# Expert gathers in tiles of 128 neighbouring slots instead of one gather per pair of experts

## The chip, the cores and the metric

The kernel runs on one core of one Trainium2 chip. The metric is the device time of one execution in microseconds (us). Before the change the median of three runs is 798.98 us (797.65 to 806.09). TensorE is called PE here, VectorE DVE, ScalarE ACT, GpSimd POOL; SP only issues DMA transfers.

## The reference, cut to what matters

Four sequences of 512 tokens with 256 features go through four blocks, each with a layer norm ahead of it and a residual around it: a token mixer, a mixture of experts, a retention block, and the same mixture of experts again. Everything is float32. The change touches the mixture of experts alone, which runs twice (layer 0 and layer 1 below):

```
scores = sigmoid(x @ gate_w);  6 of 64 experts per token, 4 of 8 groups;  weights normed, times 2.5
order  = argsort(flat_e);  pos = place of a token in its expert's list
valid  = pos < CAP                      # CAP = 48: an expert takes its first 48 tokens
buf[e, slot] = x[token]                 # 64 experts x 48 slots x 256
h   = silu(buf @ w_gate[e]) * (buf @ w_up[e])        # 256 -> 96
out = h @ w_down[e]                                  # 96 -> 256
y[token] += weight * out[e, slot];  y += shared expert(x)
```

## The kernel before, in words

All 2048 tokens' normed rows lie in device memory as `zrows`, 320 numbers a token: 256 features and the 64 routing weights. Each expert keeps its first 48 tokens. This list (`firsts`, 64 experts x 48) is made on DVE; a number in it is N minus the token, and 0 where a slot is empty.

**Slots and pairs.** Two experts make a pair, 32 pairs in a layer. A pair fills a 128-row tile: expert 0 in rows 0 to 47, expert 1 in rows 64 to 111. `slot_rows` (L1430) spreads the list to that layout (L1432, into `spread`), PE turns it with a one-hot product (L946) so that slots are partitions and pairs columns, and DVE makes the indices: `src_idx` and `src_ring` for gathers, `dst_idx` for scatters. An empty or unused slot has a token number past the end; a gather skips such a row, and a scatter sends it to a spare row.

**The stage.** The pairs go in four turns of eight (RING = 8). For each pair POOL issues two indirect DMAs: a gather of 112 rows of `zrows` into `xg` (L487), and a scatter that adds 112 rows of `slot_out` to `acc` in device memory (L493). Eight gathers go out first. Then POOL walks through the pairs (`turn_step`, L498): for pair k it waits until the pair's output stands in `slot_out`, issues the gather of pair k + 8 into the slot that has come free, waits until the scatter two before has landed, and issues the scatter. The last turn has scatters alone.

**PE, ACT and DVE** follow the pairs in steps (`pair_steps`, L445), written out so that a step does four things for four neighbouring pairs: `rows` of pair k (two 128x128 transposes, L967, and ACT's copy of them to `xgT`, L689), `gate_up` of pair k - 1 (four products, two per expert, L978, and ACT's Silu, L694), `hidden` of pair k - 2 (DVE multiplies gate, up and routing weight, L1473, PE turns that, L986, ACT copies it, L698), and `down` of pair k - 3 (L994; DVE copies it out, L1485). The routing weight is read from column 256 + expert of the gathered row, since slots are partitions there too.

**Weights** come over SP's queue: eight places for pairs; a pair's next load (384 KB and 192 KB) goes out when the pair before it in that place has been through `down` (`stream_pairs`). The first pairs and the last turn have places of their own, filled ahead.

**Before the stage** the shared expert runs on the same engines. Its last part is `shared_turn` of sequence 3 (L861), `shared_down` of 2 and 3 (L824), ACT's copy (L606) and a DMA from ACT's queue into `acc`; the first `hidden` of the pairs waits for that DMA, since the same place holds the output slots. PE does the one-hot product L946 ahead of `shared_turn` of sequence 3. **After the stage** the next block loads `acc`, once every scatter has landed.

## Time and profile before

| | |
|---|---|
| median of three runs | 798.98 us |
| the profiled execution's own time | 801.58 us |
| its span in the trace | 799.6 us |
| busy: PE, DVE, ACT, POOL | 631.2, 477.5, 280.7, 246.1 us |
| gathers on POOL (L487) | 64, 64.4 us busy |
| scatters on POOL (L493) | 64, 94.9 us busy |
| mean granted clock of PE | 0.902 of full speed |

Busy time is an instruction's time on its engine; a POOL row for an indirect DMA is the time in which POOL prepares and issues it, and the transfer comes after it. "Idle before" is the time in which the engine stood still ahead of an instruction, and the arrow names what ended it; "issue" there means that nothing in the profile was waited for. A granted clock of 1.00 is 2.4 GHz, and 0.50 is 1.2 GHz.

### The profile page before, as it was taken

The page shows a single profiled execution, that of the slowest core. Times are in us where ns is not written, and L with a number is a line of the kernel's source. Part 1 is how long each engine was busy: PE and PEld are TensorE (multiplying, and loading weights), DVE is VectorE, ACT ScalarE, POOL GpSimd, SP SyncE. Part 2 cuts the span into 40 slices and gives each one's busy share as a digit, 9 for nine tenths or more (in the row PEclk, how much of TensorE's full clock was granted, in tenths as well). Part 3 has the DMA queues.
Part 4 walks back from the last instruction along what each step waited for, and adds up shares of the span by engine and source line. Part 5 has one row for each costly group of instructions (what it writes and reads, how often), then busy time and mean ns, then how long its engine had stood idle before and what let it go on. Part 6 is the DMA issues. An engine that isn't in the chain of part 4 may idle for free.

```text
span 799.6 us, 11019 instructions
## 1 busy us (share of the span) xinstructions
PE 631.2 (79%) x3188; PEld 402.7 (50%) x3188; DVE 477.5 (60%) x1467; ACT 280.7 (35%) x577; POOL 246.1 (31%) x190
## 2 busy tenths in 40 slices
PE   2779989989998777964699999999996868897600
PEld 1345846647587533431247666576665754343200
DVE  5353788888867443433654668867948883334306
ACT  1445164263425532320043354333442534223200
POOL 0103002003002467885122302302211126778720
PEclk9979999999999998798699999978998979659955
DMA  9991100100189669644790004100005744894469
GB/s 311 375 320 59 54 0 33 52 34 0 54 332 334 196 139 230 128 60 51 249 303 1 27 27 139 47 5 33 20 35 188 257 141 128 197 237 65 63 182 366
DMA packets 68364, 109.34 MB, mean 137 GB/s; under 512 B 7368, under 2 KB 46775, under 8 KB 67808
## 3 DMA queue, kind: packets, MB, share of 16 engines
q1 hardware_dynamic: 51392, 88.11, 32.9%
q0 software_dynamic: 11264, 12.31, 10.3%
q10 hardware_dynamic: 5664, 8.39, 2.9%
q8 instruction: 20, 0.33, 0.2%
q14 instruction: 24, 0.20, 0.1%
HBM read 77.35 MB, written 35.65 MB: 141 GB/s over the span
## 4 chain that ended last, share of the span: by engine, by line
PE 38%; DVE 22%; DMA 14%; issue 10%; DVEq 7%; POOL 3%; ACT 3%; ACTq 0%; POOLq 0%; SPq 0%
PE bank L824 10%; DMA acc<-arena,dst_ring 8%; PE bank L816 7%; PE bank L1004 7%; DMA arena<-zrows,src_ring 3%; PE bank L978 3%; PE bank L1117 2%; DMA arena<-acc 2%; DVE firsts L1287 2%; DVEq L1291 2%; POOL arena L487 2%; PE bank L1113 1%; PE bank L1090 1%; PE bank L994 1%; POOL acc L493 1%
## 5 line engine op out<-in xcount | busy, mean ns | idle before, releaser
L824 PE MATMUL bank<-wregion,arena 128*128 128x256 f32 x512 | 115.2, 384 | 2.7 <-DVE arena L1374 2.7
L816 PE MATMUL bank<-arena,wregion 128*128 128x512 f32 x224 | 103.2, 615 | 7.8 <-DVE arena L1193 4.5
L824 PEld LDWEIGHTS bank<-wregion,arena 128*128 128x128 f32 x512 | 97.6, 192 | 19.9 <-DVE arena L1374 3.5
L1473 DVE SCALAR_TENSOR_TENSOR arena<-arena,bank 64x96 f32<-64x96 f32 x128 | 40.1, 313 | 112.7 <-ACT arena L694 95.4
L493 POOL DMA_INDIRECT acc<-arena,dst_ring x64 | 94.9, 1482 | 33.9 <-issue 18.5
L1004 PE MATMUL bank<-wregion,arena 128*128 128x512 f32 x192 | 90.2, 616 | 5.4 <-ACT arena L774 2.8
L487 POOL DMA_INDIRECT arena<-zrows,src_ring x64 | 64.4, 1007 | 35.6 <-issue 21.9
L816 PEld LDWEIGHTS bank<-arena,wregion 128*128 128x128 f32 x224 | 43.1, 197 | 60.7 <-issue 48.8
L1004 PEld LDWEIGHTS bank<-wregion,arena 128*128 128x128 f32 x192 | 36.0, 196 | 47.6 <-issue 39.0
L967 PE MATMUL bank<-ident_s,arena 128*128 128x128 f32 x128 | 30.9, 328 | 35.6 <-DMA arena<-zrows,src_ring 33.2
L553 POOL TENSOR_TENSOR arena<-arena 128x512 f32<-128x512 f32 x16 | 21.1, 1321 | 117.7 <-ACT arena L773 117.7
L689 ACT ACTIVATE arena<-bank 128x256 f32<-128x256 f32 x64 | 24.6, 384 | 83.2 <-PE bank L967 82.9
L967 PEld LDWEIGHTS bank<-ident_s,arena 128*128 128x128 f32 x128 | 14.3, 156 | 65.0 <-issue 64.9
L1496 DVE TENSOR_TENSOR arena<-arena 128x512 f32<-128x512 f32 (+1 forms) x21 | 19.2, 920 | 38.9 <-DMA arena<-acc 36.0
L978 PE MATMUL bank<-wgu_ring,arena 128*64 128x192 f32 x304 | 41.9, 408 | 0.0
L546 POOL TENSOR_TENSOR arena<-arena 128x512 f32<-128x512 f32 x16 | 20.3, 1270 | 65.5 <-DVE arena L1562 65.5
L1287 DVE MAX8 firsts<-key 64x8 f32<-64x560 f32 x48 | 35.2, 734 | 3.1
L483 POOL TENSOR_TENSOR arena<-arena 128x1024 f32<-128x1024 f32 x3 | 5.8, 1926 | 101.2 <-ACT arena L630 101.2
L1117 PEld LDWEIGHTS bank<-arena 128*128 128x128 f32 x256 | 35.2, 204 | 2.1
L1117 PE MATMUL bank<-arena 128*128 128x64 f32 x256 | 34.3, 283 | 0.0
L1485 DVE COPY arena<-bank 128x256 f32<-128x256 f32 x64 | 27.2, 425 | 7.2 <-PE bank L994 5.6
L994 PE MATMUL bank<-wdn_ring,arena 96*64 96x256 f32 x152 | 30.3, 484 | 0.0
(192 smaller groups left out, 1083.5 us busy)
## 6 DMA issues: line engine op xcount, KB each, us to landing
wgu_ring<-w_gu SPq DMA_DIRECT2D x38, 384.0 KB, 4.3
arena<-w_gu SPq DMA_DIRECT2D x26, 384.0 KB, 7.3
acc<-zero SPq DMA_DIRECT2D x4, 2304.0 KB, 16.7
arena<-acc SPq DMA_DIRECT2D x18, 512.0 KB, 6.9
wdn_ring<-w_down SPq DMA_DIRECT2D x38, 192.0 KB, 5.8
zrows<-zW SPq DMA_DIRECT2D x8, 640.0 KB, 3.6
arena<-w_down SPq DMA_DIRECT2D x26, 192.0 KB, 4.9
acc<-ybuf SPq DMA_DIRECT2D x8, 512.0 KB, 3.0
```

What stands on the lines that cost most here:

```text
L487: pool.indirect_dma_start(xg[0:USED, k, :], None, zrows[:, :], bass.IndirectOffsetOnAxis(ap=src_ring[0:USED, k:k + 1], axis=0), bounds_che ...
L493: pool.indirect_dma_start(a[:, :], bass.IndirectOffsetOnAxis(ap=dst_ring[0:USED, k:k + 1], axis=0), slot_out[0:USED, k, :], None, bounds_c ...
L816: last = pe.matmul(bank[:, dst + m, :], w[:, kb, at + m * P:at + (m + 1) * P], src[:, kb, :], start=(kb == 0), stop=(kb == KB - 1))
L824: last = pe.matmul(bank[:, dst + s // 2, (s % 2) * D:(s % 2 + 1) * D], lhs(s, kb), w[:, kb, :], start=(kb == 0), stop=(kb == blocks_in - 1))
L967: last = pe.transpose(bank[:, j % 2, kb * P:(kb + 1) * P], xg[:, slot, kb * P:(kb + 1) * P], ident_s[:])
L978: last = pe.matmul(bank[e * SLOT:(e + 1) * SLOT, 2 + j % 2, 0:2 * F], xgT[:, j % 2, kb, e * SLOT:(e + 1) * SLOT], wgu[:, c:c + 2 * F], sta ...
L994: last = pe.matmul(bank[e * SLOT:(e + 1) * SLOT, 6 + j % 2, 0:D], h2T[0:F, j % 2, e * SLOT:(e + 1) * SLOT], wdn[:, e * D:(e + 1) * D], sta ...
L1004: last = pe.matmul(bank[:, at, :], wT[:, kb, s * P:(s + 1) * P], w[:, kb, :], start=(kb == 0), stop=(kb == KB - 1))
L1117: last = pe.matmul(bank[:, 4 + s % 2, h * DV:(h + 1) * DV], smT[:, s % 2, r, m, :], vtok[:, s, h * DV:(h + 1) * DV], start=(s == 0), stop= ...
L1287: dve.max(top, key[:])
L1473: last = dve.scalar_tensor_tensor(out=h2[rows, j % 2, :], in0=sg2[rows, j % 2, :], scalar=w, in1=bank[rows, 2 + j % 2, F:2 * F], op0=ALU.m ...
L1485: dve.tensor_copy(slot_out[:, slot, :], bank[:, 6 + j % 2, 0:D]).then_inc(S["out_ready"], 1)
```

## The change

- A turn's eight pairs have 8 x 96 = 768 slots, which are now cut into six tiles of 128 neighbouring slots with no gap (TILES = 6). A gather fetches one tile, 128 rows. There are 24 gathers in a layer in place of 32, and three for every four pairs; the step of every fourth pair has none.
- PE turns a tile with three transposes: two 128x128 ones of the features and one of the 64 routing weights. ACT copies 128x384 of it into a strip `xgT` of 16 + 384 columns that holds three tiles. A pair is 112 columns of that strip: 16 columns of no meaning, then 48 and 48.
- The second expert's products have 48 rows in place of 64. The routing weights come to the slots' rows by one small product more for each pair (112x2), and DVE reads them from PSUM.
- The index work has two layouts now: a wide one for gathers (64x384, three one-hot products) and one for scatters (64x96, one product as before). Gathers' indices are written without the step over `tokf`.
- In `hidden`, `down` and the copies 112 rows are handled in place of 128.

```diff
+TILES = RING * 2 * CAP // P
+WIDE = TILES // 2 * P
+PAD = SLOT - CAP
...
-        xg = take(RING, ROW)
+        xg = take(TILES, ROW)
-        xgT = take(2, KB, P)
+        xgT = take(KB + 1, PAD + WIDE)
...
+        PAIR_ROWS = (0, 0, SLOT), (1, SLOT, USED)
+        def tiles_to(turn, layer, j):
+            return turn * TILES + (layer * TURNS * TILES + j // 4 * 3 + min(j % 4, 2) + 1)
...                                                       # POOL
-                            if not last:
-                                gather(k)
+                            if not last and k % 4 < 3:
+                                gather(k // 4 * 3 + k % 4)
...
-                for k in range(RING):
-                    gather(k)
+                for t in range(TILES):
+                    gather(t)
...                                                       # ACT
-                    act.wait_ge(S["xt_done"], n)
-                    act.activation(xgT[:, j % 2], bank[:, j % 2, 0:KB * P].rearrange("p (k m) -> p k m", k=KB),
+                    if j % 4 == 3:
+                        return
+                    t = j // 4 * 3 + j % 4
+                    act.wait_ge(S["xt_done"], tiles_to(turn, layer, j))
+                    act.activation(xgT[:, :, PAD + t % 3 * P:PAD + (t % 3 + 1) * P],
+                                   bank[:, t % 2, 0:(KB + 1) * P].rearrange("p (k m) -> p k m", k=KB + 1),
...                                                       # PE
-                pe.wait_ge(S["spread_ready"], layer + 1)
-                pe.matmul(bank[:, TOK_BANK, 0:PAIRS], spread[:], pairsel_s[:], start=True, stop=True).then_inc(S["tok_done"], 1)
+                pe.wait_ge(S["spread_ready"], layer * 2 + 1)
+                for u in range(WIDE // P):
+                    last = pe.matmul(bank[:, TOK_BANK, u * GROUPS:(u + 1) * GROUPS], wide_spread[:, u * P:(u + 1) * P],
+                                     marks_s[:, 2 + GROUPS:2 + 2 * GROUPS], start=True, stop=True)
+                last.then_inc(S["tok_done"], 1)
+                pe.wait_ge(S["spread_ready"], layer * 2 + 2)
+                pe.matmul(bank[:, SLOT_BANK, 0:PAIRS], pair_spread, pairsel_s[:], start=True, stop=True)\
+                    .then_inc(S["tok_done"], 1)
...
-                    pe.wait_ge(gathered[slot], turn * 16 + 16 * (layer * TURNS + 1 + j // RING))
+                    if j % 4 == 3:
+                        return
+                    t = j // 4 * 3 + j % 4
+                    pe.wait_ge(gathered[t], turn * 16 + 16 * (layer * TURNS + 1))
+                    pe.transpose(bank[0:E, t % 2, KB * P:(KB + 1) * P], xg[:, t, D:ROW], ident_s[:])\
+                      .then_inc(S["xt_done"], 1)
...
+                    at = j % 4 * 2 * CAP
+                            pe.matmul(bank[lo:hi, 2 + j % 2, 0:2 * F], xgT[:, kb, at + lo:at + hi],
+                                      wgu[:, c:c + 2 * F], start=(kb == 0), stop=(kb == KB - 1))
+                    pe.matmul(bank[0:USED, 2 + j % 2, 2 * F:2 * F + 2], xgT[0:E, KB, at:at + USED],
+                              ident_s[0:E, bass.ds(turn * (2 * RING) + 2 * j, 2)], start=True, stop=True)\
+                      .then_inc(S["gu_done"], 1)
...                                                       # DVE
+                spread_out(wide_spread.rearrange("e (n c) -> e n c", n=GROUPS), GROUPS, marks_s[:, 2:2 + GROUPS, None])\
+                    .then_inc(S["spread_ready"], 1)
+                dve.wait_ge(S["tok_done"], layer * 2 + 1)
+                dve.tensor_scalar(src_ring[:].rearrange("p (g u) -> p g u", g=2), wide[:, 0:2], -1.0, float(N),
+                                  ALU.mult, ALU.add).then_inc(S["src_ready"], 1)
-                        w = xg[rows, slot, bass.ds(turn * (2 * RING) + (D + 2 * j + e), 1)]
+                                                        scalar=bank[lo:hi, 2 + j % 2, 2 * F + e:2 * F + e + 1],
```

Three places where the order of instructions moves.

POOL at the beginning of a layer's pairs, before: the first eight gathers and the first two pairs of the walk (the first pair's gather stands with the eight, as the ninth). 4352x256 is the scatter's target.

```order
L487 DMA arena<-zrows,src_ring 112x320 x9
L493 DMA acc<-arena,dst_ring 4352x256
L487 DMA arena<-zrows,src_ring 112x320
L493 DMA acc<-arena,dst_ring 4352x256
L487 DMA arena<-zrows,src_ring 112x320
```

From there gather and scatter alternate up to the last turn, which has eight scatters.

The same place on POOL now, six gathers and the first four pairs:

```order
L497 DMA arena<-zrows,src_ring 128x320 x7
L503 DMA acc<-arena,dst_ring 4352x256
L497 DMA arena<-zrows,src_ring 128x320
L503 DMA acc<-arena,dst_ring 4352x256
L497 DMA arena<-zrows,src_ring 128x320
L503 DMA acc<-arena,dst_ring 4352x256 x2
L497 DMA arena<-zrows,src_ring 128x320
```

The third and the fourth pair's scatters now stand back to back; this repeats every four pairs.

PE ahead of the pairs, before: the end of the shared expert (L861, L824) with the one-hot product of the indices (L946).

```order
L861 MATMUL bank<-ident_s,sh_halves 96x128 x4
L824 MATMUL bank<-wsd_s,arena 128x256 x4
L946 MATMUL bank<-pairsel_s,spread 128x32
L861 MATMUL bank<-ident_s,zT 96x128 x4
L824 MATMUL bank<-wsd_s,arena 128x256 x8
```

One product of the indices stands between the shared expert's third and fourth sequence.

The same place on PE now (L876 is `shared_turn`, L839 `shared_down`):

```order
L876 MATMUL bank<-ident_s,sh_halves 96x128 x4
L839 MATMUL bank<-wsd_s,arena 128x256 x4
L962 MATMUL bank<-marks_s,key 128x8 x3
L966 MATMUL bank<-pairsel_s,key 128x32
L876 MATMUL bank<-ident_s,zT 96x128 x4
L839 MATMUL bank<-wsd_s,arena 128x256 x8
```

Four products of the indices now stand ahead of the fourth sequence, the last of them behind a second wait for DVE.

DVE in `slot_rows`, before, up to the indices of the scatters:

```order
L1432 TENSOR_SCALAR spread<-firsts,parity_s 64x48 x2
L1434 TENSOR_SCALAR countdown_s<-countdown_s 64x512
L1435 MEMSET key 64x48
L1438 TENSOR_SCALAR tokf<-bank 128x32
L1440 CAST src_ring<-tokf 128x8
```

PE waits for L1432, and POOL's first gather for L1440.

DVE there now:

```order
L1459 TENSOR_TENSOR key<-firsts,marks_s 64x384
L1465 MEMSET key 64x128
L1459 TENSOR_TENSOR key<-firsts,marks_s 64x96
L1471 TENSOR_SCALAR src_ring<-bank 128x6
L1473 TENSOR_SCALAR src_idx<-bank 128x24
```

A wider spread stands ahead of PE's product, and one instruction in place of two behind it.

## Rows read from the trace of the kernel before

**Rows 1.** The page: POOL's busy tenths and PE's granted clock in 40 slices.
```profile
POOL 0103002003002467885122302302211126778720
PEclk9979999999999998798699999978998979659955
```

**Rows 2.** Windows of four pairs each (layer 0 from 281.7, layer 1 from 672.1).
```profile
core 0: us, PE busy (x) PEld busy (x) DVE busy (x) ACT busy (x) POOL busy (x), PEclk, DMA share, GB/s
...
294.20:308.10 13.90, 9.52 (x60) 4.53 (x60) 3.98 (x13) 3.58 (x12) 9.98 (x9) 0.88 0.90 223
308.10:321.80 13.70, 8.34 (x57) 4.08 (x55) 4.28 (x14) 3.06 (x10) 9.95 (x8) 0.89 0.94 240
...
334.20:346.60 12.40, 8.08 (x61) 3.95 (x61) 5.08 (x16) 3.57 (x12) 9.98 (x8) 1.00 0.41 59
...
684.60:699.00 14.40, 11.33 (x49) 5.03 (x51) 3.78 (x12) 2.92 (x10) 9.96 (x9) 0.60 0.82 207
699.00:712.00 13.00, 13.00 (x58) 5.46 (x54) 4.05 (x13) 3.44 (x12) 9.97 (x8) 0.50 0.97 239
```

**Rows 3.** Groups by line on POOL, 281.7 to 359.05 us (count, busy, mean ns, idle).
```profile
L493 POOL DMA_INDIRECT acc<-arena,dst_ring x25 | 37.2, 1488 | 10.4 <-issue 6.4 <-DMA acc<-arena,dst_ring 4.0
L487 POOL DMA_INDIRECT arena<-zrows,src_ring x24 | 24.2, 1007 | 10.4 <-issue 5.8 <-DVE arena L1485 4.6
```

**Rows 4.** Waits of PE, 281.7 to 359 us: us in total, times, longest.
```profile
PE bank L967 <- DMA arena<-zrows,src_ring: 18.8, 14, 2.5
```

**Rows 5.** Timeline of POOL, layer 0: start us, us, engine, line, [idle before].
```profile
343.53 1.01 POOL L487 DMA_INDIRECT arena<-zrows,src_ring  x1 [0.30 <-issue]
344.85 1.49 POOL L493 DMA_INDIRECT acc<-arena,dst_ring  x1 [0.30 <-issue]
...
357.26 1.49 POOL L493 DMA_INDIRECT acc<-arena,dst_ring  x1 [0.30 <-issue]
359.05 1.48 POOL L493 DMA_INDIRECT acc<-arena,dst_ring  x1 [0.30 <-issue]
361.69 1.46 POOL L493 DMA_INDIRECT acc<-arena,dst_ring  x1 [1.15 <-DMA acc<-arena,dst_ring]
```

**Rows 6.** DMA issues, 294 to 322 us: count, KB, median us to landing.
```profile
wgu_ring<-w_gu SPq DMA_DIRECT2D x8, 384.0 KB, 4.0
arena<-zrows,src_ring POOLq DMA_INDIRECT x9, 4.9
acc<-arena,dst_ring POOLq DMA_INDIRECT x8, 4.5
```

**Rows 7.** DMA issues, 322 to 345 us.
```profile
wgu_ring<-w_gu SPq DMA_DIRECT2D x1, 384.0 KB, 3.5
acc<-arena,dst_ring POOLq DMA_INDIRECT x8, 3.6
```

**Rows 8.** Timeline of all engines, where layer 1's pairs begin.
```profile
657.10 0.39 DVE L1432 TENSOR_SCALAR spread<-firsts,parity_s 64x48 f32<-64x48 f32 x2
657.61 0.29 PEld L946 LDWEIGHTS bank<-pairsel_s,spread 64*128 64x128 f32 x2 [0.46 <-issue]
657.94 0.39 PEld L861 LDWEIGHTS bank<-ident_s,zT 128*96 128x96 f32 x4
663.14 0.37 ACTq L609 DMA_DIRECT2D acc<-sh_halves  x1
667.08 1.31 DVE L1473 SCALAR_TENSOR_TENSOR arena<-arena,bank 64x96 f32<-64x96 f32 x4 [8.01 <-DMA acc<-sh_halves]
```

**Rows 9.** Timeline of all engines, a two-operand DVE instruction of 256 columns.
```profile
253.94 0.42 DVE L1258 TENSOR_TENSOR won<-sc,chosen 128x256 f32<-128x256 f32 x1
```

**Rows 10.** Timeline of PE, layer 1: the first product of `rows`, in neighbouring steps.
```profile
672.07 0.44 PE L967 MATMUL bank<-ident_s,arena 128*128 128x128 f32 x2
674.07 0.44 PE L967 MATMUL bank<-ident_s,arena 128*128 128x128 f32 x2
...
687.29 0.47 PE L967 MATMUL bank<-ident_s,arena 128*128 128x128 f32 x2 [3.16 <-DMA arena<-zrows,src_ring]
...
698.08 0.69 PE L967 MATMUL bank<-ident_s,arena 128*128 128x128 f32 x2
701.61 0.69 PE L967 MATMUL bank<-ident_s,arena 128*128 128x128 f32 x2
...
718.81 0.44 PE L967 MATMUL bank<-ident_s,arena 128*128 128x128 f32 x2
```

More of the change, by code:

```diff
@@ L141, in build @@
         wgu_last = take(RING, 2 * KB * 2 * F)
-        xg = take(RING, ROW)
-        pair_temps = take(2 * KB * P + 4 * F + 2 * P)
+        xg = take(TILES, ROW)
+        pair_temps = take((KB + 1) * (PAD + WIDE) + 4 * F + 2 * P)
         slot_out = take(RING, D)
@@ L198, in build @@
         bias_z = sb("bias_z", [P, SUB])
-        spread = sb("spread", [E, P])
+        wide_spread = key[:, CAP:CAP + WIDE]
+        pair_spread = key[:, CAP + WIDE:CAP + WIDE + P]
         tokf = sb("tokf", [P, PAIRS])
         empty = var
-        src_idx = sb("src_idx", [P, PAIRS], U32)
+        src_idx = sb("src_idx", [P, TURNS * TILES], U32)
         dst_idx = sb("dst_idx", [P, PAIRS], U32)
-        src_ring = sb("src_ring", [P, RING], U32)
+        src_ring = sb("src_ring", [P, TILES], U32)
         dst_ring = sb("dst_ring", [P, RING], U32)
@@ L223, in build @@
         wt_loaded = [sem(f"wt_loaded{k}") for k in range(RING)]
-        gathered = [sem(f"gathered{k}") for k in range(RING)]
+        gathered = [sem(f"gathered{t}") for t in range(TILES)]
         scattered = [sem(f"scattered{k}") for k in range(RING)]
@@ L233, in build @@
         KEY_BANKS = (6, 4, 6, 4)
-        TOK_BANK = 5
+        TOK_BANK, SLOT_BANK = 5, 4
         GATES, FIRST_GATES = ((0, 6), (1, 7), (2, 7), (3, 5)), ((2, 0), (3, 1), (0, 6), (1, 7))
@@ L973, in gate_up @@
                     pe.wait_ge(loaded, count)
-                    pe.wait_ge(S["xgT_ready"], n)
+                    pe.wait_ge(S["xgT_ready"], tiles_to(turn, layer, j))
+                    at = j % 4 * 2 * CAP
                     for kb in range(KB):
-                        for e in range(2):
+                        for e, lo, hi in PAIR_ROWS:
                             c = (e * KB + kb) * 2 * F
-                            last = pe.matmul(bank[e * SLOT:(e + 1) * SLOT, 2 + j % 2, 0:2 * F],
-                                             xgT[:, j % 2, kb, e * SLOT:(e + 1) * SLOT], wgu[:, c:c + 2 * F],
-                                             start=(kb == 0), stop=(kb == KB - 1))
-                    last.then_inc(S["gu_done"], 1)
+                            pe.matmul(bank[lo:hi, 2 + j % 2, 0:2 * F], xgT[:, kb, at + lo:at + hi],
[3 more added lines that the diff above has]
+                      .then_inc(S["gu_done"], 1)
                 def hidden(turn, j, slot, n):
@@ L992, in down @@
                     wgu, wdn, loaded, count = weights(turn, j, slot)
-                    for e in range(2):
-                        last = pe.matmul(bank[e * SLOT:(e + 1) * SLOT, 6 + j % 2, 0:D],
-                                         h2T[0:F, j % 2, e * SLOT:(e + 1) * SLOT], wdn[:, e * D:(e + 1) * D],
+                    for e, lo, hi in PAIR_ROWS:
+                        last = pe.matmul(bank[lo:hi, 6 + j % 2, 0:D], h2T[0:F, j % 2, lo:hi], wdn[:, e * D:(e + 1) * D],
                                          start=True, stop=True)
@@ L1454, in indices @@
                     first, last = (isinstance(turn, int) and turn == t for t in (0, TURNS - 1))
-                    for k in ks:
-                        if not first:
+                    if not first:
+                        for k in ks:
                             dve.wait_ge(scattered[k], turn * 16 + 16 * layer * TURNS)
-                        if not last:
-                            dve.wait_ge(gathered[k], turn * 16 + 16 * (layer * TURNS + 1))
+                    ts = range(half * TILES // 2, (half + 1) * TILES // 2)
+                    if not last:
+                        for t in ts:
+                            dve.wait_ge(gathered[t], turn * 16 + 16 * (layer * TURNS + 1))
                     dve.sem_inc(S["gated"], 1)
@@ L1469, in hidden @@
                     dve.sem_inc(S["gated"], 1)
-                    for e in range(2):
-                        rows = slice(e * SLOT, (e + 1) * SLOT)
-                        w = xg[rows, slot, bass.ds(turn * (2 * RING) + (D + 2 * j + e), 1)]
-                        last = dve.scalar_tensor_tensor(out=h2[rows, j % 2, :], in0=sg2[rows, j % 2, :], scalar=w,
-                                                        in1=bank[rows, 2 + j % 2, F:2 * F], op0=ALU.mult, op1=ALU.mult)
+                    for e, lo, hi in PAIR_ROWS:
+                        last = dve.scalar_tensor_tensor(out=h2[lo:hi, j % 2, :], in0=sg2[lo:hi, j % 2, :],
+                                                        scalar=bank[lo:hi, 2 + j % 2, 2 * F + e:2 * F + e + 1],
+                                                        in1=bank[lo:hi, 2 + j % 2, F:2 * F], op0=ALU.mult, op1=ALU.mult)
                     last.then_inc(S["h2_ready"], 1)
@@ L1651, in _ @@
             dve.memset(key[:, 0:CAP], 0.0)
-            dve.memset(spread[:], 0.0)
             dve.wait_ge(S["x0_loaded"], 16)
```

60 lines of the change are left out of this document (34 added, 26 removed).

## The prediction, written before the changed kernel was run

> **What bounds the kernel now.** The slices of the page come first [rows 1]: POOL is busy in two stretches, the two expert stages, and nearly idle elsewhere. The change touches these stretches alone, so the rest of the 799.6 us is taken as it is. Windows of four pairs inside the stages come next [rows 2]. In each of the twelve, POOL is busy for some 10.0 us. Eight of them last 12.40 to 12.50 us (one is shown); four, two in each layer, last 13.0 to 14.4 us. The line groups say what the missing 2.4 us are [rows 3]: in front of each gather and each scatter POOL stands 0.30 us in which it waits for nothing (the timeline shows it one by one [rows 5]). So POOL is full: a pair costs 1.01 + 1.49 + 2 x 0.30 = 3.10 us, and four cost 12.40, the window's own length. PE confirms it: in layer 0 its only wait is for gathers, 18.8 us in 14 waits [rows 4], while its own work takes 2.00 us a pair at the full clock [rows 10]. POOL's issue time sets the pace, not bytes and not PE.
>
> The four long windows are another matter. DMA share is 0.82 to 0.97 there, against 0.41 in a quiet one [rows 2], as eight weight loads go out between 294 and 322 us [rows 6] and one between 322 and 345 [rows 7]. A scatter lands 4.5 us after its issue in the median there, 3.6 in the quiet part [rows 6, 7], and POOL's wait for the scatter two before it costs 4.0 us in layer 0's walk [rows 3].
>
> **The change, part by part.** *Gathers.* Four pairs keep four scatters and go from four gathers to three. With g for the issue of a 128-row gather, four pairs cost 3 x (g + 0.30) + 4 x (1.49 + 0.30) = 3g + 8.06 us. No row has a 128-row gather. The low end is g = 1.01, the cost of a 112-row one [rows 3], if it does not hang on rows; the high end for cost by rows is 1.01 x 128 / 112 = 1.15. A scatter of the same 112 rows costs 1.49, so rows are not all of it, and I take the middle, 1.08: 11.30 us, a gain of 1.10 in four pairs (1.31 and 0.89 at the ends). Eight quiet windows give 8.8 us (10.5 and 7.1).
>
> The Trainium skill ("DMA: Bandwidth & Descriptors", Anatomy of one DMA) says that descriptor generation is small and that many can be emitted before the cost shows. By that g would stay at 1.01; it is the third rival below.
>
> *Scatters back to back.* The wait for the scatter two before gets less room. Where a gather is left out, the two lie 1.79 + 1.38 + 1.79 = 4.96 us apart, twice in four pairs, in place of 6.20. The tail shows what is needed when nothing else runs: 357.26 to 361.69 is 4.43 us [rows 5], that is landing (3.6) and 0.83. So in quiet windows 0.5 us is left over and nothing is lost. In the long windows a landing of 4.5 needs 5.33, so 0.37 is waited twice, 0.74 of the 1.10: a gain of 0.4 is left, four times, 1.6 us. The ends are 0 (transfers set the pace there) and 1.10 each. The DMA share bounds it too: 14.40 x 0.82, 13.00 x 0.97, 13.90 x 0.90 and 13.70 x 0.94 are 49.8 us of 55.0 in which the queues had work, so more than 5.2 cannot come back.
>
> The Trainium skill (the same page, Issuing engines are not separate DMA queues) says that transfers of all queues end on the same 16 engines and interleave, which speaks against any gain while loads run. By that the 1.6 is 0. The row agrees as far as the longer landings go.
>
> *Beginning of a stage.* The spread is 64x384 in one instruction in place of two of 64x48 (0.39 us): a two-operand instruction of 256 columns took 0.42 [rows 9], so some 0.6, 0.2 more. PE's one index product holds it for 0.33 us, 657.61 to 657.94 [rows 8]; there are four now, 1.0 more. The second wait for DVE hides behind the first three (a memset and 96 columns, some 0.4). `shared_turn` of the last sequence is 1.2 us later, and with it the shared expert's last rows and their DMA at 663.14, for which the first `hidden` waits 8.01 us [rows 8]. Nothing covers this: 1.2 us in layer 1. In layer 0 the first gathers arrive about when that DMA does, and they are only 0.4 late (0.2 + 0.7 for two more of the three products, less the 0.3 of a DVE step that is gone, and less than that where PE overlaps them), so I take 0.6. Together 1.8 us lost (1.0 to 2.4).
>
> *PE.* In four pairs there are 9 transposes for 8 and four small products; at the 0.33 of the index product that is some 0.35 us a pair. PE goes from 2.00 to 2.35 us a pair at the full clock, still under the 2.83 that POOL now needs, so it costs nothing, covered by the wait for gathers. At the low clock it is not covered. In layer 1, after a wait of 3.16 us for a gather, PE runs at 1.2 GHz (0.50 [rows 2]) from 687.29 to 718.81, at 701.61 - 698.08 = 3.53 us a pair [rows 10], slower than POOL's 3.10. POOL did not feel it, since PE is some pairs ahead: POOL needs an output eight pairs after the gather (24.8 us), and it is there some 3 us of landing and three to four steps later (12 us). Now the eight pairs are 22.7 us, a step at the low clock is some 4.0 us, and the loss of 1.2 us a pair eats the lead of some 7 us in six pairs. The stretch held nine pairs; so between 0 and 3.5 us are lost, and I take 0.4, since where PE begins the stretch closer behind POOL it has more lead.
>
> *Rest.* ACT's copy is longer (384 columns for 256) and there are three for four; ACT is busy 3.6 of 12.4 us [rows 2] and hides it. DVE (5.1) hides its scalar from PSUM, and the index copies. The tail of eight scatters keeps its 4.43 us for two. Two gathers fewer ahead of the walk cost nothing: the first scatter waits for the first output, not for them. SP's loads follow `down`, and come at PE's pace.
>
> **Sum.** 8.8 + 1.6 - 1.8 - 0.4 = 8.2 us. The profiled execution took 801.58 us around a span of 799.6; it would take 793.4. The median of the runs shown is 798.98, 2.6 us under the profiled one; from there it is **790.8 us**, 1.0% faster.
>
> **Rivals.** (1) *Transfers, or live rows, eat the gain.* 16 of a gather's 112 rows are skipped. If only live rows cost, g is up to 1.01 x 128 / 96 = 1.35 and four pairs gain 0.29: 12 x 0.29 = 3.5, less 1.8. The same comes out if scatters close behind each other land at 4.5 us in quiet windows too: 1.10 - 0.74 = 0.36. For it: the wait exists already [rows 3]. Against: 0.5 us of room in quiet windows, and scatters back to back in the tail that needed 4.43. Time 797.3.
>
> (2) *PE at 1.2 GHz becomes the bound, and it is slower.* The place is layer 1 from 687 us on; the price is 4.0 us a pair against the 3.10 of now. If the low clock lasts to the end of the gathers, some 20 pairs cost 18 us more, less the lead of some 7: 11, less layer 0's gain of 4.5: 805.5. It loses against now from some 13 pairs at the low clock on (the 4.6 us of layer 1 and the lead, at 0.9 each). For it: PE is busy 13.00 of 13.00 us at 0.50 [rows 2]. Against: it was back at full clock by 718.81 [rows 10], and in layer 0 the clock lay at 0.88 in the same place.
>
> (3) *A gather costs the same for 128 rows* (g = 1.01), and the long windows shrink with the others: 12 x 1.31 = 15.7, less 2.2: 785.5. For it: nothing yet but the 0.48 us between two operations of equal rows. Against: the high DMA share.
>
> (4) *The change doesn't do what it says*: gathers stay hidden behind scatters' landings. The order of instructions has 24 gathers for 32, and the quiet windows are full of issue, so I give this nothing of its own.
>
> **How the numbers follow.** Forecast 0.57 (786.5 to 794.5, by the ends of g and of the start), rival 1 0.21, rival 2 0.09, rival 3 0.13. The range that should hold 8 in 10 goes from 785.5 to 798: it leaves out rival 2 and the outer ends of the others. About 1%, 8 us, is what a measurement of this kernel can tell from no change; faster means under 791.0. The forecast lies on that line; rival 3 and a good half of the forecast are under it, 0.47; the rest of the forecast and nearly all of rival 1 are within 1%, 0.43; slower by over 1% is rival 2 and a little, 0.10.
>
> **What would show it.** In the changed trace: the mean of a gather on POOL against 1.08; windows of four pairs of 11.3 us in the quiet part and 0.30 us idles there; waits of POOL for scatters between 290 and 322 and between 684 and 712 us, longer than now; the first `hidden` 1.2 us later behind the spread in layer 1; PE's step in layer 1, and POOL waiting for DVE's output copies there. Wrong would be: quiet windows of 12 us or more, waits for scatters in them, or a low clock that holds PE for over 13 pairs.

## The result, and the profile after

The changed kernel takes 798.63 us in the median of 20 executions (790.99 to 819.43); the kernel before, run beside it, 801.11 (797.15 to 809.84). The ratio is 0.9938, 95% interval 0.9909 to 0.9968: some 5 us faster, where 8.2 were forecast. The time lies 0.6 us above the range. The base has moved too: 798.98 was the median of three, 801.1 is that of twenty. The medians of kernels count every execution, while the ratios and the table by clock below count only those within 1.5% of their kernel's fastest (15 of the changed kernel's 20, 6 of the 12 in the experiment with both edits), and since this limit falls on the time itself, it takes away mostly executions at a low clock.

The profiled execution took 799.16 us around a span of 797.4, against 799.6 before: 2.2 us. Where they come from is read in pieces:

| piece, us | layer 0 | layer 1 | sum | forecast |
|---|---|---|---|---|
| last list entry on DVE to start of the walk | 16.91 → 17.89 | 15.85 → 16.67 | -1.80 | -1.8 |
| walk, first gather of the walk to last scatter | 93.83 → 89.46 | 94.33 → 90.10 | +8.60 | +10.0 |
| between the two stages (end of the walk to the last list entry) | 280.74 → 284.47 | | -3.73 | 0 |
| ahead of layer 0 | 264.81 → 265.67 | | -0.86 | 0 |

The stages gained 6.8 us; 4.6 were lost where not an instruction was changed.

The windows of four pairs of the changed kernel, to be laid beside [rows 2] (span start to end, length, busy time of each engine, granted clock, DMA share, GB/s), layer 0 first, then layer 1:

```profile
283.56:294.79 11.23, 11.23 (x91) 6.52 (x87) 5.61 (x18) 4.46 (x15) 9.09 (x8) 1.00 0.44 74
294.79:309.16 14.37, 11.53 (x93) 6.71 (x91) 5.80 (x18) 4.47 (x15) 9.12 (x7) 1.00 0.99 268
309.16:321.84 12.68, 8.17 (x46) 4.34 (x42) 3.25 (x11) 1.99 (x6) 9.12 (x7) 0.68 0.79 192
321.84:333.10 11.26, 11.26 (x53) 6.16 (x51) 3.47 (x11) 2.52 (x8) 9.13 (x7) 0.50 0.85 217
333.10:345.41 12.31, 12.31 (x82) 6.78 (x79) 5.00 (x16) 3.95 (x13) 9.13 (x7) 0.81 0.41 60
345.41:356.66 11.25, 11.25 (x89) 6.58 (x88) 5.56 (x17) 4.43 (x14) 9.13 (x7) 1.00 0.48 72
...
699.64:711.45 11.81, 11.81 (x53) 6.16 (x51) 3.65 (x12) 2.52 (x8) 9.11 (x8) 0.50 0.88 221
711.45:725.07 13.62, 13.62 (x103) 8.05 (x104) 5.72 (x18) 5.37 (x17) 9.12 (x7) 0.94 0.75 192
725.07:736.32 11.25, 8.72 (x71) 5.02 (x69) 4.44 (x14) 3.20 (x11) 9.11 (x8) 1.00 0.45 65
```

POOL's busy time for four pairs is 9.12 us in place of 10.0, and where nothing else is late a window is 11.23 to 11.26 us, as forecast (11.30). New is the first figure behind the length: PE counts as busy through the whole of most windows (the ends of its products are modelled, so how full it is shows better in its steps, below). Two windows that had POOL's pace before, from 333.10 and from 711.45, are 1.06 and 2.37 us too long. The kernel before had been at a low clock beside loads there too, and had not felt it:

```profile
321.80:334.20 12.40, 12.35 (x69) 5.53 (x67) 4.98 (x16) 4.11 (x14) 9.98 (x8) 0.71 0.65 146
...
712.00:724.40 12.40, 12.40 (x75) 5.94 (x75) 4.95 (x16) 4.30 (x15) 9.96 (x8) 0.75 0.77 171
```

The line groups on POOL in layer 0 of the changed kernel (count, busy, mean ns, idle ahead and what ended it; [rows 3] before):

```profile
L503 POOL DMA_INDIRECT acc<-arena,dst_ring x25 | 37.1, 1486 | 13.6 <-DMA acc<-arena,dst_ring 4.9 <-issue 4.6 <-DVE arena L1525 3.5
L497 POOL DMA_INDIRECT arena<-zrows,src_ring x18 | 19.0, 1057 | 12.1 <-DVE arena L1525 6.8 <-issue 5.0 <-DMA acc<-arena,dst_ring 0.3
```

A gather of 128 rows takes 1.057 us, a scatter what it took. POOL's idle time that DVE's output copies (L1525) ended grew from 4.6 to 10.3 us, but 6.52 us of that is the wait for the first output, ahead of the walk (3.38 before). Inside this walk one such wait is longer than the usual 0.30: 1.47 us at 303.65, at the full clock, where PE itself had waited for gathers (0.94 and 1.83 us). What grew inside the walks is POOL's wait for scatters: up to the 24th scatter of each layer it comes to 8.5 us beyond the 0.30 in the two layers together, 4.8 before. The timeline of POOL shows the long waits in the two windows:

```profile
335.11 1.49 POOL L503 DMA_INDIRECT acc<-arena,dst_ring  x1 [0.95 <-DMA acc<-arena,dst_ring]
...
340.48 1.07 POOL L497 DMA_INDIRECT arena<-zrows,src_ring  x1 [0.68 <-issue]
...
713.68 1.50 POOL L503 DMA_INDIRECT acc<-arena,dst_ring  x1 [1.18 <-issue]
...
723.30 1.47 POOL L503 DMA_INDIRECT acc<-arena,dst_ring  x1 [1.80 <-DMA acc<-arena,dst_ring]
```

Two are waits for the landing of the scatter two before; two are "issue", for which the profile names nothing.

PE has lost most of its slack. Its waits for gathers in layer 0's walk [rows 4], 18.8 us in 14 times before, are now:

```profile
PE bank L992 <- DMA arena<-zrows,src_ring: 7.3, 3, 4.5
```

And the timeline of PE, the first transpose of neighbouring steps, with start and length ([rows 10] before):

```profile
706.47 0.69 PE L992 MATMUL bank<-ident_s,arena 128*128 128x128 f32 x2
710.63 0.69 PE L992 MATMUL bank<-ident_s,arena 128*128 128x128 f32 x2
...
718.23 0.44 PE L992 MATMUL bank<-ident_s,arena 128*128 128x128 f32 x2
720.59 0.44 PE L992 MATMUL bank<-ident_s,arena 128*128 128x128 f32 x2
722.95 0.44 PE L992 MATMUL bank<-ident_s,arena 128*128 128x128 f32 x2
```

A step is 2.36 us at the full clock and 4.16 at the low one (2.35 and 4.0 in the prediction); POOL wants one each 2.81 us.

### The profile page after: what moved, and what is told of

Its sections match the earlier page's. It is cut to its first block, busy times and chain, and to the rows that moved or that the text cites. A ratio compares the mean times of both kernels' runs of the same rounds, so it can differ in the third digit from the quotient of the medians.

```text
span 797.4 us, 11284 instructions
## 1 busy us (share of the span) xinstructions
PE 652.5 (82%) x3344; PEld 430.8 (54%) x3344; DVE 481.5 (60%) x1468; ACT 278.4 (35%) x561; POOL 230.8 (29%) x174
## 4 chain that ended last, share of the span: by engine, by line
PE 42%; DVE 23%; DMA 13%; issue 8%; DVEq 8%; ACT 3%; POOL 3%; ACTq 0%; POOLq 0%; SPq 0%
PE bank L839 11%; DMA acc<-arena,dst_ring 7%; PE bank L1031 6%; PE bank L831 6%; PE bank L1004 3%; PE bank L1144 3%; DMA arena<-acc 2%; DVE firsts L1314 2%; DVEq L1318 2%; PE bank L1022 2%; DMA arena<-zrows,src_ring 2%; POOL acc L503 2%; PE bank L1140 1%; PE bank L1117 1%; PE bank L992 1%
## 5 line engine op out<-in xcount | busy, mean ns | idle before, releaser
L839 PE MATMUL bank<-wregion,arena 128*128 128x256 f32 x512 | 115.5, 384 | 2.8 <-DVE arena L1401 2.7
L839 PEld LDWEIGHTS bank<-wregion,arena 128*128 128x128 f32 x512 | 97.6, 192 | 20.3 <-DVE arena L1401 4.0
L1512 DVE SCALAR_TENSOR_TENSOR arena<-arena,bank 64x96 f32<-64x96 f32 (+1 forms) x128 | 41.1, 321 | 105.2 <-ACT arena L708 86.6
L497 POOL DMA_INDIRECT arena<-zrows,src_ring x48 | 50.4, 1049 | 37.7 <-issue 18.7
L702 ACT ACTIVATE arena<-bank 128x384 f32<-128x384 f32 x48 | 23.4, 491 | 57.1 <-PE bank L993 57.1
L1144 PEld LDWEIGHTS bank<-arena 128*128 128x128 f32 x256 | 39.2, 224 | 2.7
L1004 PE MATMUL bank<-wgu_ring,arena 128*64 128x192 f32 (+1 forms) x304 | 39.9, 392 | 0.0
L1144 PE MATMUL bank<-arena 128*128 128x64 f32 x256 | 37.8, 302 | 0.0
L708 ACT ACTIVATE arena<-bank 112x96 f32<-112x96 f32 x64 | 16.1, 251 | 59.5 <-PE bank L1006 59.5
L992 PE MATMUL bank<-ident_s,arena 128*128 128x128 f32 x96 | 22.7, 323 | 16.9 <-DMA arena<-zrows,src_ring 14.5
L1525 DVE COPY arena<-bank 112x256 f32<-112x256 f32 x64 | 27.2, 425 | 8.1 <-PE bank L1022 6.2
L992 PEld LDWEIGHTS bank<-ident_s,arena 128*128 128x128 f32 x96 | 10.5, 153 | 37.5 <-issue 37.5
```

What stands on the lines that cost most here:

```text
L497: pool.indirect_dma_start(xg[:, t, :], None, zrows[:, :], bass.IndirectOffsetOnAxis(ap=src_ring[:, t:t + 1], axis=0), bounds_check=N - 1, ...
L702: act.activation(xgT[:, :, PAD + t % 3 * P:PAD + (t % 3 + 1) * P], bank[:, t % 2, 0:(KB + 1) * P].rearrange("p (k m) -> p k m", k=KB + 1), ...
L839: last = pe.matmul(bank[:, dst + s // 2, (s % 2) * D:(s % 2 + 1) * D], lhs(s, kb), w[:, kb, :], start=(kb == 0), stop=(kb == blocks_in - 1))
L992: pe.transpose(bank[:, t % 2, kb * P:(kb + 1) * P], xg[:, t, kb * P:(kb + 1) * P], ident_s[:])
L1004: pe.matmul(bank[lo:hi, 2 + j % 2, 0:2 * F], xgT[:, kb, at + lo:at + hi], wgu[:, c:c + 2 * F], start=(kb == 0), stop=(kb == KB - 1))
L1144: last = pe.matmul(bank[:, 4 + s % 2, h * DV:(h + 1) * DV], smT[:, s % 2, r, m, :], vtok[:, s, h * DV:(h + 1) * DV], start=(s == 0), stop= ...
```

## The time against the granted clock

Each execution comes with its mean granted clock. Grouped by it (medians; number of executions in brackets; the last column is the slope of a straight line through the single times, with two standard errors):

| kernel | clock 0.90 or more | clock under 0.89 | us for 0.01 less clock |
|---|---|---|---|
| before | 800.2 (6) | 801.9 (30) | 0.9 ± 0.9 (61) |
| changed | 794.2 (16) | 801.9 (4) | 2.8 ± 0.9 (25) |
| changed, less PE work | 792.7 (1) | 799.3 (6) | 3.1 ± 1.6 (11) |
| before, with the change's PE work | 799.7 (5) | 805.8 (1) | 1.7 ± 1.7 (9) |
| changed, more PE work | none | 818.0 (4) | 6.2 ± 4.7 (4) |

By these medians the change is worth 6.0 us where the clock was high and nothing where it was low, though only four of its executions are in the low group. Its line is steeper than that of the kernel before by 1.9 ± 1.3 us for 0.01. By this its median depends on how often the clock fell. The table is an observation: the clock was not set by anyone, not all executions ran on one chip, and a stretch in which PE stands still is shown at 0.50 too (the last 19 us of the kernel before), so a longer wait lowers the mean clock by itself. What half clock does in the walk was then looked for in the traces of the experiments.

## The experiments

Theory A: POOL's faster pace and PE's added work have together taken PE's slack, so that a stretch at 1.2 GHz now holds the pairs; the stages themselves gain what was forecast, and the rest comes and goes with such stretches. Rival B: the part between the stages is longer for good. Rival C: only new waits for scatters are missing.

**The changed kernel once more** (no edit).

> The changed kernel once more, for the spread of its times and a second profile. Theory A (the walk of each layer is 4 to 4.5 us shorter, the beginning of each 0.8 to 1.0 longer, together 6.8 us; what is missing in the measured 5 is PE at 1.2 GHz, which comes and goes from run to run, inside the walk and outside of it): the two walks again 8 to 9 us shorter than the 93.8 and 94.3 of before; the block between the layers within 3 us of either 280.7 (before) or 284.5 (after), by how long PE was at 1.2 GHz there; ratio to the kernel before 0.990 to 0.997. Rival B (the block between the layers is made slower by the change): 284 us or more there again, with the clock as good as in the kernel before. Rival C (only the wait for scatters, back to back, is what is missing): the same waits at the same places, 2 us in the two quiet windows.

Measured: 797.37 us (12 executions), ratio 0.9941 (0.9898 to 0.9985). The profiled one took 793.13: walks of 88.85 and 90.00 us, as in the first profile of the change, and from the last scatter of layer 0 to the first gather of layer 1 282.19 us, where the first profile of the change had 287.99 and the kernel before 283.92. Rival B falls. That part follows its own low clock: with some 31, 36, 49, 61 and 63 us of it (experiment 4, this, before, changed, experiment 2; stretches without PE work are among them) it takes 279.8, 282.2, 283.9, 288.0 and 288.1 us. Windows of it, changed kernel and, last, the kernel before:

```profile
590.00:600.00 10.00, 9.96 (x47) 8.42 (x48) 5.33 (x19) 3.04 (x6) 1.26 (x1) 0.51 0.01 2
600.00:610.00 10.00, 9.12 (x33) 7.71 (x33) 5.44 (x33) 1.09 (x2) 1.26 (x1) 0.50 0.00 0
610.00:620.00 10.00, 6.90 (x27) 5.64 (x27) 8.17 (x25) 2.28 (x4) 1.26 (x1) 0.50 0.93 345
...
530.00:540.00 10.00, 10.00 (x53) 8.59 (x52) 5.02 (x16) 1.67 (x5) 1.26 (x1) 0.52 0.00 0
```

The same code is at a low clock in other places (before: 0.52 from 530 to 540 us, 0.79 up to 550, 0.66 from 610 to 620). So the 3.73 us there go with the clock of one execution and not with the change.

Rival C does not fall: beyond the 0.30, POOL's waits for scatters are 7.2 us in these two walks. But this profile also shows PE holding POOL in the changed kernel itself. In layer 1 four pairs take 12.98 us for 11.25; PE is busy throughout and at half clock up to some 702 us, and then POOL waits 2.04 us for an output copy:

```profile
693.22:706.20 12.98, 12.98 (x72) 7.10 (x70) 4.34 (x14) 3.48 (x11) 9.11 (x8) 0.65 0.92 219
699.00:702.00 3.00, 3.00 (x15) 1.53 (x15) 1.31 (x5) 0.87 (x3) 2.39 (x3) 0.50 0.95 271
...
704.43 1.47 POOL L503 DMA_INDIRECT acc<-arena,dst_ring  x1 [2.04 <-DVE arena L1525]
```

With a second such wait in layer 0 (1.15 us at 323.73, behind half clock from 308.94 to 317) this is 2.6 us beyond the 0.30.

**Less PE work**: no transpose of the routing weights and no small product; the outputs are not multiplied by their weights.

```diff
-                    pe.transpose(bank[0:E, t % 2, KB * P:(KB + 1) * P], xg[:, t, D:ROW], ident_s[:])
-                    pe.matmul(bank[0:USED, 2 + j % 2, 2 * F:2 * F + 2], xgT[0:E, KB, at:at + USED], ...)
-                                     scalar=bank[lo:hi, 2 + j % 2, 2 * F + e:2 * F + e + 1],
+                                     scalar=scale_z[lo:hi, e:e + 1],
```

> The changed kernel without what the change adds on PE in the pairs: no transpose of the routing weights and no small product; DVE multiplies by another number, so the routing weights are left out. PE's step goes from 2.36 back to about 2.0 us at the full clock, and from 4.16 to 3.5 at the low one. Theory A: POOL's walk is only shorter where PE held it, 0 to 2 us; the time is 1 to 3 us under the changed kernel's in the mean, and the spread of times is smaller. Rival C: the walk is as in the changed kernel within 0.5 us, since scatters' landings set it. Rival B: the block between the layers is still 284 us.

Measured: 798.03 us, ratio 0.9961 (0.9922 to 0.9999): no gain over the change is shown, and theory A's figure is missed. But its executions had less clock (median 0.889 against 0.903). At a mean clock of 0.89 the straight lines give 797.7 for it and 799.5 for the change, 1.8 ± 1.7 us apart. In its profile the walks are 90.99 and 89.86 us, no shorter than the changed kernel's. The first window of its walk fell into a low stretch:

```profile
283.27:296.17 12.90, 12.90 (x64) 5.94 (x63) 4.45 (x14) 3.49 (x13) 9.08 (x7) 0.56 0.38 51
```

Four pairs take 12.90 us with PE always busy, against 15.51 in such a stretch with the work (experiment 4). Both are above the 11.25 of POOL's own pace: at the beginning of a walk, where POOL has just waited for the first output, half clock holds POOL even without the added work.

**More PE work**: the small product twice.

```diff
+                    for again in range(2):
                         pe.matmul(bank[0:USED, 2 + j % 2, 2 * F:2 * F + 2], xgT[0:E, KB, at:at + USED], ...)
```

> The changed kernel with the small product of each pair issued twice: PE's step goes from 2.36 to some 2.65 us at the full clock (POOL needs 2.81) and from 4.16 to 4.7 at the low one. Theory A: stretches at the low clock now hold POOL: waits of POOL for DVE's output copies appear, 2 to 6 us over both layers, and the time is 2 to 5 us over the changed kernel's. Rival C: no change within 1 us, because PE still hides behind POOL.

Measured: 820.88 us (6 executions), ratio 1.0193 (1.0112 to 1.0273), some 20 us over the changed kernel, where theory A expected 2 to 5. Layer 0's walk takes 109.18 us, layer 1's 90.12, with the same instructions. Windows of layer 0, the second one of four pairs:

```profile
333.00:350.50 17.50, 17.50 (x83) 10.08 (x81) 4.50 (x14) 3.69 (x12) 9.50 (x8) 0.50 0.37 50
350.50:367.70 17.20, 17.20 (x81) 9.85 (x79) 4.43 (x13) 3.51 (x11) 9.16 (x8) 0.50 0.33 47
```

PE at 1.2 GHz, busy without a gap, 4.3 us a pair, POOL waiting 1.4 to 2.0 us for DVE's output copy once a pair. Layer 0 was at half clock from 316 to 383 us. Layer 1 was so for a shorter time (0.56 from 714.20 to 726.20), and there the walk is no longer than the changed kernel's, 90.12 us against 90.10. This is the second rival of the prediction, in a kernel with one small product more: nothing added where half clock was short, 19 us where it lasted.

**Scatters of 96 rows**, the 16 unused ones left out:

```diff
-  ap=dst_ring[0:USED, k:k + 1], axis=0), slot_out[0:USED, k, :], ...
+  ap=dst_ring[0:2 * CAP, k:k + 1], axis=0), slot_out[PAD:USED, k, :], ...
```

> The changed kernel with scatters of the 96 rows that are slots, without the 16 rows of no meaning. Rival C (landings of scatters that stand back to back set the pace): issue 1.49 goes towards 1.4, landings are shorter, the new waits in quiet windows go, and the walk is 3 to 6 us shorter in each layer (8 scatters in the tail at 4.4 us for two count too). Theory A: the walk is shorter by the issue alone, 32 times the difference, 0 to 3 us a layer, where PE keeps up.

Measured: 794.21 us (6 executions), ratio 0.9899 (0.984 to 0.9958). A scatter takes 1.43 to 1.44 us for 1.49. Layer 1's walk is 87.50 us. Layer 0's is 95.75, and its first window says why:

```profile
283.82:299.33 15.51, 15.51 (x72) 8.16 (x70) 4.50 (x14) 3.51 (x11) 8.90 (x8) 0.50 0.31 44
```

The DMA share is 0.31, so no transfer is in the way; PE is at half clock, and POOL waits for DVE's copies. Rival C does not give such a window. It has a part in layer 1's gain of 2.6 us, though: 1.6 us are the shorter issue (32 times 0.05), and the waits for scatters beyond the 0.30 fell from 4.5 to 2.6 us.

**The kernel before with the change's PE work**, and nothing else:

```diff
+                    if j % 4 < 3:
+                        last = pe.transpose(bank[0:E, j % 2, KB * P:(KB + 1) * P], xg[:, slot, D:ROW], ident_s[:])
...
+                    last = pe.matmul(bank[0:USED, 2 + j % 2, 2 * F:2 * F + 2], ident_s[0:E, 0:USED], ident_s[0:E, 0:2], ...)
```

> The kernel before with what the change adds on PE in the pairs, and nothing else of it: a third transpose in three of four steps and a small product of two columns in each; their results are not used. POOL keeps 32 gathers and 12.40 us for four pairs. Theory A (PE at the low clock takes some 15.5 us for four pairs with the added work and then holds POOL): quiet windows stay 12.40 at the full clock; where the low clock lasts, windows of 13 to 16 us and waits of POOL for DVE's output copies come up; the time is 0 to 4 us over the kernel before, with a wider spread. Rival E (PE's added work is free behind POOL, as the prediction has it at the full clock): ratio 0.999 to 1.001 and walks of 93.8 to 94.5 us in both layers.

Measured: 801.73 us, ratio 0.9996 (0.9959 to 1.0032). Walks of 94.55 and 94.82 us, 0.7 and 0.5 longer than before. A quiet window of layer 0, and two windows of layer 1 with stretches at half clock:

```profile
334.89:347.30 12.41, 9.59 (x72) 5.32 (x73) 5.06 (x16) 3.60 (x12) 9.97 (x8) 1.00 0.44 60
...
708.48:720.88 12.40, 11.70 (x53) 5.99 (x53) 3.44 (x11) 2.71 (x9) 9.96 (x9) 0.52 0.76 175
720.88:733.28 12.40, 12.40 (x66) 6.28 (x63) 3.54 (x11) 3.23 (x11) 9.96 (x9) 0.65 0.44 61
```

PE has 2.8 us of slack in the first window, and 11.8 us of waits for gathers in layer 0 remain. In layer 1 PE took 4.0 to 4.2 us a step from 710.91 to 727.50, and POOL kept its 12.40 us; theory A's windows of 13 to 16 us did not come. POOL waited 1.2 to 1.7 us for an output copy three times, at the full clock beside loads. Behind POOL's old pace the added work is free to within 1.2 us in the two walks, and some 20 us of half clock inside a walk were absorbed. In the first profile of the changed kernel the window from 321.84 to 333.10, all of it at half clock, kept POOL's 11.26 us too, while the two stretches in experiment 1 were felt.

**The shared expert's last turn ahead of the index products**, to win the 1.8 us of the start back:

```diff
+                shared_turn(layer, 3)
                 pe.wait_ge(S["spread_ready"], layer * 2 + 1)
...
+                shared_down(layer, 2)
+                shared_down(layer, 3)
                 pe.wait_ge(S["spread_ready"], layer * 2 + 2)
...
-                shared_turn(layer, 3)
-                shared_down(layer, 2)
-                shared_down(layer, 3)
```

> The changed kernel with PE's order ahead of the pairs changed: the last sequence of the shared expert is turned before the index products, and the product for the scatters' indices goes behind shared_down. Theory A: the time from the last search of the token lists to the walk's first gather goes from 16.7 to 17.1 us (changed kernel, layers 1 and 0; the gathers follow POOL's first one as before) to 15.8 to 16.3, since the first hidden waits for the shared expert's last DMA; 1.5 to 2 us in all, hardly to be told in the time, ratio to the kernel before 0.990 to 0.994. If the gathers themselves hold the first pairs, nothing changes there.

Measured: 812.88 us (6 executions), ratio 1.0123 (1.0063 to 1.0183): slower, against the expectation. The first `hidden` stands 1.4 us earlier, and no longer behind the DMA (timeline of DVE; 278.61 with 9.36 us behind that DMA in the changed kernel, whose first gather starts within 0.1 us of this one's):

```profile
277.18 0.66 DVE L1512 SCALAR_TENSOR_TENSOR arena<-arena,bank 64x96 f32<-64x96 f32 x2 [4.38 <-ACT arena L708]
```

But from the first gather to the walk it now takes 15.41 and 15.07 us in place of 14.27 and 13.15, and windows of PE tell of the clock (layer 0, layer 1):

```profile
278.00:282.00 4.00, 4.00 (x22) 2.34 (x18) 0.64 (x2) 0.78 (x4) 0.00 (x0) 0.50 0.05 15
282.00:286.00 4.00, 4.00 (x19) 2.10 (x18) 1.30 (x5) 0.84 (x4) 1.00 (x1) 0.50 0.00 0
...
669.00:673.00 4.00, 4.00 (x20) 1.97 (x18) 1.30 (x5) 1.00 (x3) 0.00 (x0) 0.50 0.02 4
673.00:677.00 4.00, 4.00 (x20) 2.03 (x18) 1.06 (x3) 0.91 (x3) 2.53 (x2) 0.50 0.21 36
```

In both layers PE begins the pairs at half clock, and POOL waits for outputs; the first windows are 13.77 and 15.57 us, the walks 93.02 and 97.63. In the changed kernel a short low stretch lay at 270 to 274 us of layer 0 (0.64), under the last shared products, and at 278 to 282 the clock was 1.00. The wait that was saved was worth less than the half clock that stood there. With this edit it stood at the beginning of all four walks that were profiled (two here, two in the next experiment), without it at two of the eighteen others (layer 0 of experiments 2 and 4); that the edit brings it about is suggested by this and not shown. Whether the index products cost the 1.8 us is not told apart by this run.

**Both together** (turn first, 96-row scatters).

> Both edits that made the changed kernel shorter in places: scatters of 96 rows and the last sequence turned first. If their gains add up: 1.6 us a layer from the issue of the scatters and up to 1 from the tail, 0.8 a layer at the beginning, so some 6 us under the changed kernel, ratio to the kernel before 0.985 to 0.990. Where PE runs at 1.2 GHz in a walk, that walk is 5 to 8 us longer than 87.5 whatever POOL saves (theory A).

Measured: 800.49 us (12 executions), ratio 0.9902 (0.9853 to 0.9952). The same low stretch at the start: 15.39 and 15.24 us to the walk, first windows of 13.80 and 13.83. No better than 96-row scatters alone.

**96-row scatters again, and with less PE work** (the edits of both; weights left out in the second).

> The change with scatters of 96 rows, timed once more, to see how its times go with the granted clock of each execution. Theory A (POOL's faster pace has taken PE's slack, so at 1.2 GHz PE holds the pairs): executions at a mean granted clock of 0.90 or more take 792 to 794 us, those under 0.89 take 800 to 806, so 4 to 5 us for each 0.01 of the mean clock, where the kernel before shows 1.6. Rival F (96 rows spare time at either level): 4 us under the change's 802.0 at a mean clock of 0.89, so 798, and about 1.6 us for each 0.01, as before.

> Scatters of 96 rows, and without the third transpose of a tile and the small product of a pair (the outputs are not multiplied by their routing weights). Theory A: PE's step is back at some 2.0 us at the full clock and 3.5 at half of it, so the low clock costs less; at a mean granted clock of 0.89 the time is 4 us under the same kernel with that work (as it was for scatters of 112 rows: 798.1 against 802.0), 795 to 798, at 0.905 it is 791 to 793, and 0.01 of the clock is worth 3 to 3.5 us. Rival G (the dependence on the clock comes from the blocks outside the expert stages): the same dependence as with the work, 4 to 5 us for each 0.01, and no difference at equal clock.

The 4 to 5 us for 0.01 of clock in these texts stand against 2.8 in the table. The first: 794.13 us (12 executions), ratio 0.9944 (0.9908 to 0.998); 793.4 at a clock of 0.90 or more, as theory A said; under 0.89 the comparison holds none, and 2.2 ± 1.7 us for 0.01 does not tell the two theories apart. The second: 789.51 us (6), ratio 0.9874 (0.982 to 0.9929). At a clock of 0.90 the lines give 789.4 against 794.5 for all runs with 96 rows and the work: the sign of theory A, which had asked for 4 us. But it leads at a high clock too (786.9 in 3 against 793.1 in 9), which theory A does not say, since at the full clock the work is hidden; the first windows of the two are 11.03 and 11.05 us, and the two walks together are 178.1 us in its profile, 178.5 in the profile of the kernel with the work. So where this lead comes from is not shown. Rival G, no difference at equal clock, falls; with 5 executions the slope stays open.

## Why the prediction was wrong, point by point

- **What bounds the kernel: right.** POOL's issue time set the pace, and leaving out one of eight operations gave 11.23 to 11.26 us for four pairs where nothing else was late.
- **The gather: right.** 1.057 us against 1.08 taken, which was the middle between two bounds, so that it came so close is in part luck. From 112 to 128 rows it rose by 0.05 us (1.007 before), from 112 to 96 rows the scatter fell by 0.05: some 3 ns a row in the walk, the rest fixed. In the gathers ahead of the walk, which follow each other without scatters, 112 rows took 0.99 us and 128 rows 1.00 after the first two. The Trainium skill ("DMA: Bandwidth & Descriptors", Anatomy of one DMA) says that descriptor generation is small and that many descriptors go out before its cost shows; a rise this small agrees. What set the pace is the 1.0 to 1.5 us of each operation. The third rival, no rise at all, is out.
- **Quiet windows: 8.8 forecast, 4.25 measured, the step that failed first.** "In quiet windows 0.5 us is left over and nothing is lost" did not hold. Four of eight gained 1.15 to 1.23 each. The windows from 333.10 and from 711.45 us lost 3.4 us together to the waits shown above, 2.2 of them put down to scatters and the rest to nothing that the profile names; the last windows of the layers gave back 0.8 and 0.9, as three scatters now follow one another ahead of the last turn, and the tail gained 2.4, which I had at nothing. That the walks still gained 8.6 of the 10.0 forecast is owed to this tail, and so to luck. I had counted four windows with loads and eight quiet ones, by their lengths; the DMA share says six with loads (0.65 and 0.77 in the two shown of before). In the kernel before, the 6.20 us between scatters covered the longer landings there. With 4.96 they are no longer covered, and a wait stands in the window behind the loads too (0.95 us at 335.11).
- **Long windows: 1.6 forecast, 1.9 measured.** A window with a DMA share of 0.85 ran at POOL's full pace, 11.26 us; one at 0.99 took 14.37 us, 0.5 longer than before. The Trainium skill (the same page, Issuing engines are not separate DMA queues) says that the transfers of all queues share 16 engines and interleave, from which the prediction had worked out 0; the window at 0.99 agrees with that, the one at 0.85 does not.
- **Start of a stage: the sum was right by luck.** 0.98 and 0.82 us, 1.80 together, where 0.6 and 1.2 were forecast; two errors of 0.38 cancel.
- **PE: 0.4 us forecast, the second term that was mis-sized.** The step itself was right (2.36 and 4.16 us; five small products at 0.33 us for four pairs would be 0.41 a pair, not the 0.35 taken, and 0.36 was measured), and so was the mechanism of the second rival. What was wrong is its weight. "Costs nothing, covered by the wait for gathers": the cover shrank from 18.8 to 7.3 us and is gone in most windows. The 0.4 us, for layer 1 from 687 us on, were read from one execution, in which the low stretch had lain there. In the two profiled executions of the changed kernel half clock lay in the walks of both layers; behind it POOL had no wait that the profile puts down to an output copy in the first, and 2.6 us of them in the second, and in the version with 96-row scatters the first window alone took 15.51 us for 11.05. Over executions the change gains 6.0 us at a high clock and none at a low one, and 9 of its 25 were under 0.895. The second rival, at 0.09, was a whole loss in one layer or nothing; the traces show it as part of a loss, in either layer.
- **"The rest of the 799.6 us is taken as it is": wrong for one pair of executions.** It moved by 4.6 us with the clock between the stages. And a base of three executions stood 2.1 us under that of twenty; with it, 8.2 us would have led to 792.9 and the range to 800.1, so the 0.6 us by which the time left the range are less than the base alone moved.

What is shown: half clock makes PE hold POOL's walk, for 2.6 us in one profile of the changed kernel (experiment 1) and for longer in its versions (windows of experiments 2, 3, 4 and 6), while the old pace absorbed some 20 us of it with the same work (experiment 5). The waits for scatters grew as well, from 4.8 us to 8.5 and 7.2, so both took from the gain. That the clock is why the executions of the change differ so much is argued from the table and not shown. What stays open: what decides in an execution where the clock falls, and why the version without the PE work leads at a high clock as well, though its walks are no shorter.

No version was shown to beat the changed kernel beyond doubt: with 96-row scatters it takes 793.1 us (9) against 794.2 (16) at a high clock, and its ratios, 0.9899 and 0.9944, lie on both sides of the change's.

## What to carry to other kernels

Where an engine's issue time sets the pace, fewer and larger operations pay by their fixed part, and bounds from rows of another size put it within about 2% here. Before such a gain is booked, see whether transfers that landed unnoticed while more operations were issued still do (the waits for scatters went from 4.8 to 8.5 us), and put the next engine's step beside the new pace at both levels of the clock: an engine with 16% of slack at full speed (2.36 of 2.81 us) has none at half (4.16 us), and one small product more added nothing in one layer and 19 us in the other. Look at the clock of every execution and compare kernels at equal clock; one profile shows one place at which it fell.

## What the runs showed of the hardware that was not expected

- The granted clock stays at 1.2 GHz while PE is busy without a gap on small float32 products: 67 us in experiment 3, from 316 to 383 us. In the changed kernel it fell about a wait of PE (4.51 us for a gather, up to 315.54) and rose while PE was busy throughout (333.10 to 345.41).
- Where a wait of a few us ahead of a stage was taken away, half clock stood in the stage's first pairs, in both layers and in both kernels with that edit (0.50 in the 4 us on either side of the first gather of each of the four walks); without the edit it did so in two walks of eighteen. Why is not shown.
- In the walk an indirect DMA by rows costs POOL some 3 ns a row (0.05 us for 16 rows, gather and scatter alike); by estimate 0.7 to 1.2 us do not hang on rows (1.057 - 128 x 0.003 and 1.49 - 112 x 0.003). In gathers that follow each other without scatters, 16 rows made a difference of 0.01 us (0.99 and 1.00).
- Half clock inside a walk need not be felt: with PE at 4.0 to 4.2 us a step for some 20 us, POOL kept its windows of 12.40 us (experiment 5).
